# A ring of six slots instead of five, and forward groups of six tiles instead of eight, in an L1-distance attention kernel

**Trace summary.** The page is one execution under the profiler, slowest core; times in us unless marked ns, Lnnn a source line. Parts: engine busy times, 40 slices in busy tenths (PEclk is TensorE's granted clock), DMA queues, the critical chain, the costliest instruction groups (busy, mean ns, idle before and its releaser), DMA issues. The chain is left out here.

```text
span 8687.3 us, 238228 instructions
## 1 busy us (share of the span) xinstructions
PE 8174.6 (94%) x105384; PEld 3442.0 (40%) x105384; DVE 8046.6 (93%) x6906; ACT 7721.2 (89%) x3712; POOL 41.0 (0%) x36
## 2 busy tenths in 40 slices
PE   8699999999999999999999999999999999999999
PEld 3243443444344343434434343443434344343433
DVE  4699999999999999999999999999999999999984
ACT  2599999999999999999999999999999999999976
POOL 1000000000000000000000000000000000000000
PEclk8899999999999999999999999999999999999999
DMA  4310100001010000101000010100001010100000
GB/s 132 92 24 2 24 2 21 6 2 24 2 24 2 20 6 2 24 2 24 2 20 6 2 24 2 24 2 20 6 2 24 2 24 2 21 6 2 2 19 8
DMA packets 150368, 142.14 MB, mean 16 GB/s; under 512 B 115384, under 2 KB 121528, under 8 KB 148776
## 3 DMA queue, kind: packets, MB, share of 16 engines
q1 hardware_dynamic: 135711, 105.19, 5.3%
q10 hardware_dynamic: 13584, 21.06, 0.8%
HBM read 84.15 MB, written 42.05 MB: 15 GB/s over the span
## 5 line engine op out<-in xcount | busy, mean ns | idle before, releaser
L917 ACT ACTIVATE ring<-qx,xs 128x3000 f32<-128x3000 f32 x2624 | 7175.0, 2790 | 622.4 <-PE sc L865 622.2
L865 PE MATMUL sc<-ring,window 128*32 128x375 f32 x90112 | 7355.6, 480 | 393.1 <-DVE ring L955 393.1
L1012 DVE TENSOR_SCALAR ring<-qx,xs 128x3000 f32<-128x3000 f32 x2624 | 4713.0, 1832 | 44.4 <-PE sc L865 44.2
L865 PEld LDWEIGHTS sc<-ring,window 128*32 128x32 f32 x90112 | 2897.2, 110 | 4578.9 <-issue 3717.1
L955 DVE SCALAR_TENSOR_TENSOR ring<-qx,xs,ring 128x3000 f32<-128x3000 f32 x384 | 1284.0, 3344 | 13.6
L952 DVE TENSOR_SCALAR ring<-qx,xs,ratio 128x750 f32<-128x750 f32 x1536 | 926.8, 668 | 218.9 <-PE sc L865 208.6
L942 DVE TENSOR_SCALAR sc<-kept,kx 128x750 f32<-128x750 f32 x385 | 385.2, 1000 | 2.1
L984 DVE STREAM_TRANSPOSE ext<-ex 128x768 f32<-128x768 f32 x385 | 374.1, 972 | 0.6
L827 PEld LDWEIGHTS acc<-ext,vf 128*32 128x32 f32 x9408 | 266.1, 109 | 125.9 <-issue 125.0
L813 PE MATMUL acc<-ex,vb 128*32 128x376 f32 x3088 | 313.8, 478 | 1.5 <-DVE ex L971 1.5
L827 PE MATMUL acc<-ext,vf 128*32 128x128 f32 (+1 forms) x9408 | 312.8, 270 | 0.2 <-DVE ext L984 0.2
(11 more groups left out here) (169 smaller groups left out, 887.5 us busy)
## 6 DMA issues: line engine op xcount, KB each, us to landing
qx<-scratch_qk SPq DMA_DIRECT2D x240, 187.5 KB
scratch_v<-ext SPq DMA_DIRECT2D x21, 960.0 KB, 7.9
scratch_qk<-qx ACTq DMA_DIRECT2D x32, 375.0 KB, 5.8
vb<-scratch_v SPq DMA_DIRECT2D x240, 46.0 KB
vf<-scratch_v SPq DMA_DIRECT2D x120, 88.0 KB
scratch_v<-ext ACTq DMA_DIRECT2D x4, 960.0 KB, 9.1
qx<-scratch_qk ACTq DMA_DIRECT2D x16, 187.5 KB
vb<-scratch_v SPq DMA_DIRECT2D x120, 1.0 KB
```

Of the source, the lines that this page charges most:

```text
L865: mm = pe.matmul(bank[32 * j:32 * j + 32, h, 0:HALF], window[:, min(part, 1), HALF_NH * g + j, QUADS - 1 - quad:QUADS + 31 - quad], ring[: ...
L917: act.activation(flat(ring[:, k % RING, :, :]), flat(qx[g][:, part, :, :]), ACT.Abs, bias=xs[g][:, 1, part, c:c + 1], scale=0.5).then_inc( ...
L1012: vec.tensor_scalar(flat(ring[:, k % RING, :, :]), flat(qx[g][:, part, :, :]), xs[g][:, 0, part, c:c + 1], xs[g][:, 1, part, c:c + 1], ALU ...
```

**Old kernel.**

| what | value |
|---|---|
| time, median of 3 | 8686.44 us |
| profiled execution, its own time | 8689.04 us |
| its span in the trace | 8687.3 us |
| PE busy | 8174.6 us (94%) |
| DVE busy | 8046.6 us (93%) |
| ACT busy | 7721.2 us (89%) |
| mean granted TensorE clock | 0.987 |

**Task.**

```python
def attn(x):                                  # x = layernorm(h)
    v = (x @ wqv_w.T + wqv_b).reshape(b, t, 3 * h, d)
    q, vf, vb = v[:, :, :h], v[:, :, h:2*h], v[:, :, 2*h:]
    k = x[:, :, None, :] * wk
    a = -sum_w |q[b,s,h,w] - k[b,t,h,w]| / sqrt(64)          # 750 x 750 per batch and head
    a = softmax(concat([a, 0]), axis=s)[:, :t]
    bf = einsum('bsdh,bshw->bdhw', a, vf)                    # "forward"
    bb = einsum('bdsh,bshw->bdhw', a, vb)                    # "back"
    o = (bf + bb).sum(heads)
    y = (o * sigmoid(1.702 * o)) @ fanin_w.T + fanin_b
    return x + y
h = h + attn(layernorm(h));  h = h + ffn(layernorm(h))
```

**Modification.**

`RING` goes from 5 to 6 and `GROUP` from 8 to 6, so that a pair has four forward groups (`NG` = 4) in place of three. The two `ext` buffers become one tensor of 2 x 24 x 4 x 6 x 8 values a partition, and the counts on `group_done` are written by `NG`. The parts of the stage before that borrowed `ext` as scratch borrow `qx` where it is now too small. In DVE, the wait for `ex_made` stands ahead of `key_sums` and `fill` in place of inside `fill`.

```diff
-GROUP = 8
+GROUP = 6
 NG = NT // GROUP
-RING = 5
+RING = 6
...
-        self.ext = [sbuf(ctx, f"ext{k}", [128, NBLK, 4, GROUP, QUADS]) for k in range(2)]
+        self.exts = sbuf(ctx, "exts", [128, 2, NBLK, 4, GROUP, QUADS])
+        self.ext = [self.exts[:, k, :, :, :, :] for k in range(2)]
...
-            x7 = at.flat_ext(0, 0, 7)[:, 0:TOK]
+            x7 = at.qx[0][0:7, :, :, :].rearrange("p a j c -> p (a j c)")
...
-            vs = [at.flat_ext(0, 0, VCH)[:, k * 2048:(k + 1) * 2048].rearrange("p (h c) -> p h c", h=2) for k in range(NVS)]
+            vs = [at.flat_ext(0, 0, VCH)[:, k * 2048:(k + 1) * 2048].rearrange("p (h c) -> p h c", h=2) for k in range(NVS - 1)]
+            vs.append(at.qx[1][0:VCH, 1, :, :].rearrange("p j c -> p (j c)")[:, 0:2048].rearrange("p (h c) -> p h c", h=2))
...
-                def fill(pairs, g, t, done):
+                def fill(pairs, g, t):
                     par = t % 2
                     vec.wait_ge(kx_made, pairs)
-                    vec.wait_ge(ex_made, done)
...
                     if t % GROUP == 0:
-                        vec.wait_ge(group_done, n * NG + (t // GROUP + 3))
+                        vec.wait_ge(group_done, n * NG + (t // GROUP + NG))
...
-                    vec.wait_ge(group_done, n * NG + 4)
+                    vec.wait_ge(group_done, n * NG + (NG + 1))
...
                             if due(FILL_AT, i, t):
+                                vec.wait_ge(ex_made, n * NT + (t + 2))
                                 if t == NT - 1:
                                     key_sums(n + 2, 1 - g)
-                                    fill(n + 2, 1 - g, 0, n * NT + (t + 2))
+                                    fill(n + 2, 1 - g, 0)
                                 else:
-                                    fill(n + 1, g, t + 1, n * NT + (t + 2))
+                                    fill(n + 1, g, t + 1)
```

More of the change, by code:

```diff
@@ L118, in flat_ext @@
     def flat_ext(self, k, lo, hi):
-        return self.ext[k][lo:hi, :, :, :, :].rearrange("p k h t r -> p (k h t r)")
+        return self.exts[lo:hi, k, :, :, :, :].rearrange("p k h t r -> p (k h t r)")
     def load_part(self, part, queue, n, b, g, scratch_x, scratch_qk, scratch_ks, scratch_v):
@@ L222, in phase_tokens @@
             x10 = sbuf(inner, "x10", [128, B // 2, HALF])
-            x7 = at.flat_ext(0, 0, 7)[:, 0:TOK]
+            x7 = at.qx[0][0:7, :, :, :].rearrange("p a j c -> p (a j c)")
             state = sbuf(inner, "state", [128, B, L + 2])
-            last = at.flat_ext(1, 0, 128)[:, 0:B * (L + 2)].rearrange("p (b l) -> p b l", b=B)
+            last = at.exts[:, :, :, :, :, :].rearrange("p a k h t r -> p (a k h t r)")[:, 0:B * (L + 2)].rearrange("p (b l) -> p b l", b=B)
             ps = [psum(inner, f"ps{k}", [128, 2, 512]) for k in range(4)]
@@ L1035, in _ @@
                 key_sums(1, 0)
-                fill(1, 0, 0, 1)
+                fill(1, 0, 0)
                 with vec.Fori(0, B) as b:
```

**Forecast.** The prediction took a PE-DVE handshake, once a tile, to bound the attention loop. About 290 us of DVE idle time, less 40 us of waits left, took off 250 us, giving 8435 us, range 8390 to 8510 us.

**Effect.** The kernel now needs 3.5% less time.

The changed kernel takes 8384.95 us (median of 4 runs, 8382.72 to 8389.23) against 8685.18 us before: 300 us less, a ratio of 0.9654 (95% interval 0.9637 to 0.9671). The profiled execution took 8385.55 us, its span is 8383.8 us, and the mean granted TensorE clock is 0.989, where it was 0.987. The clock is not where the gain comes from: a record of PE's step matmuls has a mean of 480 ns before and 479 after.

What follows compares the result with a forecast made beforehand.

Steps and rivals of the forecast that it cites:

- Why PE and DVE waited for each other: Attention loop: five slots give 5.2 us of PE steps against DVE's 5.75 us joined step; six, 6.5 us, end the wait.
- DVE becomes the bound: Attention loop: once the wait goes, DVE, with more work a tile than PE, sets the time.
- The forward matmuls cost PE 32 us more, off the path: Forward matmuls: 768 records a pair instead of 576, about 2 us a pair, 32 us in all, within PE's slack.
- 40 us of DVE's idle time stay, at the short last tile and the start of a pair, and 250 go: Attention loop: of about 290 us of DVE idle time, 40 us of waits stay and 250 us come off.
- No more than that can be won while DVE has the same work: Attention loop: DVE's idle time, 286 us in 7900, about 290 in the loop, is the most that can be won.

**Why the prediction was right in its mechanism and too small in its gain.**

The prediction was 8435 us with a range of 8390 to 8510, and the kernel takes 8384.95 us, below the range. The main cause of the gain is the sixth ring slot: with the ring put back to five, and all else of the change kept, the kernel takes 8684.97 us, the time before (8685.24 us). The slot removes a wait at the joined step (`both`, the first step of every tile) between VectorE (DVE), which makes it, and TensorE (PE), which sums it.

- **Why PE and DVE waited for each other**: right. The joined step takes DVE 5.75 us, five slots give it four PE steps of 1.31 us ahead, six give five. DVE's waits for that slot fell from 339 to 10, and PE's for the end of the step from 393 us in all to 115. PE's did not go wholly, as the prediction had said they would: 70 us stay at the first tile of the pairs and 43 us after the tiles in which PE has no forward matmuls and runs ahead of DVE.
- **DVE becomes the bound**: right. It works 99.2% of the loop. With 146 us taken out of its scaling the time fell by 83 us more, and then DVE waited for PE again (42 us, where it was 5); so this bound has PE some 80 us behind it.
- **The forward matmuls cost PE 32 us more, off the path**: off the path was right, the 32 us were not there. Over the run they took 312.8 us before and 310.6 us after, and 309.0 us when the groups were cut to four tiles. A line drawn through 128 and 120 columns was too short to reach to 96.
- **40 us of DVE's idle time stay, at the short last tile and the start of a pair, and 250 go**: near in size, 59 us stay and 243 went, but partly by luck. 27 of the 59 us are short waits of DVE for its own instruction ahead, in every tile, before the change as after it, which the prediction did not name; 16 us more stand where the loop over the batches turns, at the start of every second pair.
- **"No more than that can be won while DVE has the same work"**: this is the step that failed. It took DVE's busy time as a floor. But the busy time of an engine is the union of its instructions, and two DVE instructions that follow each other without a wait overlap by some 0.085 us. A wait takes this overlap away too, and the union then counts it as work. With the waits gone, DVE's busy time in the loop fell by 57.5 us, at two places above all: at the joined step (overlap of 0 before, 29 us after) and at the step behind the scaling (7 and 31 us). One wait put back at the joined step, which DVE could meet as soon as its own instruction had ended, raised its busy time by 29.6 us and the time by 51 us, 46 of them in the loop. So the sum should have been 250 + 57 us, about 8380 us, and the range was too high for want of this term. The trace before had what it takes: the prediction itself counted 0.60 us for each of the four short operations of the joined step, whose mean is 667 ns; the difference is this overlap, three times in four operations. At 0.085 us for each of the 352 joints at the joined step and the 368 behind the scaling, less the 7 us of overlap that were there, the estimate is 54 us.

The Trainium skill bears on this in two places. In "Perfetto Trace Analysis", section "Optimizing Scalar/DVE Operations", it gives a DVE instruction on SBUF a data-access overhead of some 60 ns, and says that the profile shows about twice that, since the half in which the write is acknowledged overlaps with the next instruction; the trace agrees in kind, with an overlap of 0.085 us. In "VectorE: DVE Perf Modes", section "The DRAIN you can't avoid", the Trainium skill says of eight copies, with a semaphore after each or only after the last, that "the semaphore costs nothing extra here". It does not say whether each copy waited for the one before; where DVE did wait, with 368 waits for its own instruction put in ahead of the joined steps, the cost was 0.13 us each.

That the attention begins 2.8 us earlier after the change, at 307.1 us of the span where it was 309.9, need not come from the change: in the four experiments, which leave the stage ahead of it as the change made it but for one scratch buffer, it began at 305.1, 305.6, 306.8 and 311.2 us.

**What to carry to other kernels.**

In a ring between two engines, the slots that are ready ahead of the consumer must last it for as long as the producer's slowest step takes; here four slots lasted 5.2 us against a step of 5.75 us, PE lost 1 us in each of 384 tiles, and with one more slot its waits fell from 384 to 67. What pays for the slot may be worth nothing in itself: cutting another buffer to smaller groups changed the time by less than 0.1% and made the room. An engine's idle time is not all that its waits cost (here 243 us of 300): add for each wait the overlap of neighbouring instructions, which is read from the start of the next against the end of the one before where no wait stands between.

**What the runs showed of the hardware that was not expected.**

- In the trace, DVE instructions that need not wait begin about 0.085 us before the one ahead has ended (medians of 0.077 to 0.092 us at the joints of the loop); behind a wait for their own engine they begin 0.035 to 0.04 us after it.
- With four column groups of 32 in turn, a forward fp32 record took 33.9 ns of PE's busy time at 128 columns, 25.4 at 96 (234.0 us for 9216) and 16.8 at 64 (258.1 us for 15360): in this range its time goes with its columns, 0.26 ns each. The Trainium skill, "TensorEngine Tiling (Array Packing)", section "Instruction Overhead", gives each matmul an overhead of some 60 cycles and says that one column takes as long as 60; at 64 columns and more no part shows here that would be added to the columns.
- Scaling 32 columns instead of 768 took 242 ns instead of 621, so that, by a straight line through these two lengths, an estimated 226 ns of the instruction's time do not go with its columns ((621 - 242) / 736 = 0.515 ns a column, 16.5 ns for 32).
